# VectorE instead of GpSimd multiplies the first two groups' expert activations with the gate rows, and the places of the tasks between the scan steps are laid out anew

**Profiler page.** One profiled execution on the slowest core, in us unless ns is written; L12 is line 12 of the kernel. 1 busy time (PEld: TensorE's weight loads), 2 busy tenths in 40 slices (PEclk: granted clock), 3 DMA queues, 4 the chain that ended last, 5 costly groups with the idle time before them and its releaser, 6 DMA issues. The chain is left out here.

```text
span 190.2 us, 3070 instructions
## 1 busy us (share of the span) xinstructions
PE 156.5 (82%) x953; PEld 135.6 (71%) x953; DVE 158.8 (83%) x289; ACT 118.8 (62%) x254; POOL 111.8 (59%) x122
## 2 busy tenths in 40 slices
PE   6979959444990788969999897728999989999993
PEld 6859956323760758959988797616889988889982
DVE  5656999999929999999999999999679998313465
ACT  2364899997139997895999844897027343316410
POOL 2002199989436469786799978619998970104000
PEclk9996996997569555996999999985999999999999
DMA  2794998323930604532836461495335017010001
GB/s 68 224 307 138 212 345 306 116 55 68 305 135 22 190 24 145 189 112 87 274 120 187 133 199 58 97 271 189 124 104 159 3 35 244 0 52 7 0 0 57
DMA packets 19474, 25.48 MB, mean 134 GB/s; under 512 B 2730, under 2 KB 9858, under 8 KB 19458
## 3 DMA queue, kind: packets, MB, share of 16 engines
q1 hardware_dynamic: 18946, 25.13, 43.1%
q10 hardware_dynamic: 512, 0.16, 0.4%
HBM read 24.08 MB, written 1.20 MB: 133 GB/s over the span
## 5 line engine op out<-in xcount | busy, mean ns | idle before, releaser
L336 POOL TENSOR_TENSOR hc<-hst,c_bc 128x512 f32<-128x512 f32 x63 | 79.6, 1287 | 20.8 <-DVE hst L852 18.3
L852 DVE TENSOR_TENSOR_SCAN hst<-decay,bank 128x512 f32<-128x512 f32 x64 | 75.3, 1200 | 3.7 <-issue 3.7
L667 ACT ACTIVATE decay<-delta,aneg 128x255 f32<-128x255 f32 x128 | 52.0, 493 | 3.5 <-DVE delta L821 3.0
L1286 PE MATMUL bank<-w_dn,hid 128*128 128x256 f32 x160 | 38.7, 398 | 4.4 <-POOL hid L494 4.4
L843 DVE TENSOR_TENSOR bank<-bank,b_bc 128x512 f32<-128x512 f32 x64 | 40.7, 679 | 0.1
L1196 PE MATMUL bank<-ident,hc 128*128 128x128 f32 x256 | 38.5, 302 | 1.4 <-POOL hc L336 1.2
L1286 PEld LDWEIGHTS bank<-w_dn,hid 128*128 128x128 f32 x160 | 31.4, 201 | 9.2 <-POOL hid L494 4.8
L1196 PEld LDWEIGHTS bank<-ident,hc 128*128 128x128 f32 x256 | 33.1, 157 | 5.8 <-POOL hc L336 3.0
L1100 PE MATMUL bank<-xfT,w_ups 128*128 128x256 f32 x80 | 24.5, 306 | 1.3 <-ACT hid L637 1.3
L637 ACT ACTIVATE hid<-bank,cols 128x256 f32<-128x256 f32 x40 | 16.5, 471 | 12.7 <-PE bank L1102 12.7
L1102 PE MATMUL bank<-xfT,w_ups 128*128 128x256 f32 x80 | 23.3, 291 | 0.0
(11 more groups left out here) (134 smaller groups left out, 217.9 us busy)
## 6 DMA issues: line engine op xcount, KB each, us to landing
c_bc<-bc_hbm SPq DMA_DIRECT2D x32, 256.0 KB, 3.4
b_bc<-bc_hbm SPq DMA_DIRECT2D x31, 256.0 KB, 4.0
w_up<-gate_hbm SPq DMA_DIRECT2D x12, 256.0 KB, 4.3
x<-in_x_dram SPq DMA_DIRECT2D x2, 512.0 KB, 4.7
w_up<-in_L_ffn_w_dram SPq DMA_DIRECT2D x2, 512.0 KB, 6.1
w_dn<-in_L_ffn_w_dram SPq DMA_DIRECT2D x1, 1024.0 KB, 8.9
out_dram<-x SPq DMA_DIRECT2D x8, 128.0 KB, 2.0
ctx_nat<-in_ctx_dram SPq DMA_DIRECT2D x2, 128.0 KB, 2.3
```

Of the source, the lines that this page charges most:

```text
L336: return engine.tensor_tensor(chunked(hc[:, i % NP, :]), chunked(hst[:, i % NH, :]), both(c_bc[:, i // 2 % NC, i % 2, :]), ALU.mult)
L667: nc.scalar.activation(decay[:, i % NA, c, 1:L], delta[:, g, c, 1:L], ACT.Exp, scale=aneg[:, c, n:n + 1]).then_inc(s_decay, 1)
L852: nc.vector.tensor_tensor_scan(hst[:, i % NH], decay[:, i % NA].rearrange("p c l -> p (c l)"), p_dbu[i % 2][:], 0.0, ALU.mult, ALU.add).th ...
L1286: last = nc.tensor.matmul(o, hid32[:, p, col:col + P], w_dn[:, j, :], start=(t == 0 and h == 0 and p == 0) or (own and (t == 0 or e == NE ...
```

**Starting point.**

| | before |
|---|---|
| median of 3 runs | 191.69 us |
| span of the profiled execution | 190.2 us |
| VectorE busy | 158.8 us (83%) |
| TensorE matmul busy | 156.5 us (82%) |
| ScalarE busy | 118.8 us (62%) |
| GpSimd busy | 111.8 us (59%) |

**Computes.**

```python
# layer 1, for each of 4 batch rows
x1 = einsum('ed,bld->bel', in_proj_w, ctx)
u = silu(causal_conv4(x1, conv_w) + conv_b)
dt_lo, Bm, Cm = split(einsum('ke,bel->bkl', x_proj_w, u))
delta = softplus(dt_proj_w @ dt_lo + dt_proj_b)
for t in range(256):                      # state: 256 channels x 16
    state = state * exp(delta_t * A) + (delta_t * u_t) * B_t
    y_t = sum_n(state * C_t)
x = x + swapaxes((y + D * u) * silu(layernorm(x)))
# layer 2
xf = layernorm(x)
gates = softmax of the top 2 of xf @ gate_w, 0 elsewhere     # 8 experts
h = gelu(xf @ w1[e] + b1[e])
routed = sum_e gates[:, e] * (h @ w2[e] + b2[e])
shared = gelu(xf @ shared_w1 + shared_b1) @ shared_w2 + shared_b2
x = x + routed + shared
```

**Change tried.**

`GP` goes from 2 to 0: the eight multiplies with gate rows of groups 0 and 1 leave GpSimd's program, and VectorE's takes them at the new places of its gating tasks. On all engines but SyncE most tasks get new places between the scan steps, in the setup, in the groups' feed-forward layers and in the last one; no other operation is added or removed.

```diff
-        GP = 2
+        GP = 0
...
-        FFN = 61
+        FFN = 78
... (GpSimd)
-                if r == 1:
+                if r == 2:
                     token_rstd(g)
...
-                if k == 4:
                     up_low(2)
+                if k == 5:
                     up_low(3)
... (ScalarE)
+                if r == 2:
+                    norm_scale(g)
                 if r == 3:
-                    norm_scale(g)
+                    xfT_out(g)
+                    nc.scalar.preload_act_table_set("gelu_and_others")
+                    xfT_low(g)
                 if r == 4:
-                    xfT_out(g)
-                    xfT_low(g)
-                    nc.scalar.preload_act_table_set("gelu_and_others")
+                    logits_out(g)
                     gelu(g, 0)
-                    logits_out(g)
-                if r == 6:
                     gelu(g, 1)
                     gelu(g, 2)
+                if r == 6:
                     gatesT_out(g)
...
-                if 4 < k % STEPS <= 7:
-                    k = k // STEPS * STEPS + 4
+                if 3 < k % STEPS <= 7:
+                    k = k // STEPS * STEPS + 3
                 return min(2 * k + NA, limit)
...
-                if k == 3:
-                    rows_out(1)
+                if k == 4:
                     softplus(1)
-                    sz_turned(2)
                 if k == 5:
+                    sz_turned(3)
+                if k == 6:
                     dt_rows(2)
+                if k == 7:
+                    dt_rows(3)
+                if k == 8:
                     rows_out(2)
-                    sz_turned(3)
-                if k == 7:
                     rows_out(3)
-                if k == 8:
-                    dt_rows(3)
... (VectorE)
-                if (r, at) == (2, 0):
+                if (r, at) == (2, 2):
                     residual(g)
-                if (r, at) == (2, 2):
                     norm(g)
...
-                if (r, at) == (10, 2):
+                if (r, at) == (9, 1):
                     gating(g, 1)
-                if (r, at) == (13, 0):
+                if (r, at) == (9, 2):
                     gating(g, 2)
+                if (r, at) == (10, 1):
                     gating(g, 3)
-                if (r, at) == (14, 2):
+                if (r, at) == (11, 0):
                     gating(g, 4)
... (TensorE)
                 if (r, at) == (8, 2):
                     down(g, 0)
+                    biases(g)
                     down(g, 1)
+                if (r, at) == (9, 1):
                     down(g, 2)
-                if (r, at) == (9, 0):
+                if (r, at) == (10, 0):
                     down(g, 3)
-                if (r, at) == (9, 2):
-                    biases(g)
-                if (r, at) == (11, 0):
+                if (r, at) == (10, 2):
                     down(g, 4)
...
+                if (k, at) == (2, 0):
+                    project(2)
...
-                if (k, at) == (4, 1):
-                    project(2)
                     transpose_sz(2)
-                if (k, at) == (5, 0):
+                if (k, at) == (5, 2):
                     dt_project(1)
-                if (k, at) == (5, 1):
                     transpose_sz(3)
+                if (k, at) == (6, 1):
+                    project(3)
+                if (k, at) == (8, 2):
                     dt_project(2)
-                if (k, at) == (7, 0):
-                    project(3)
```

More of the change, by code:

```diff
@@ L496, in ffn @@
             def ffn(g, r):
-                if r == 1:
+                if r == 2:
                     token_rstd(g)
+                if r == 3:
+                    gating(g, 1)
+                if r == 4:
+                    gating(g, 2)
                 if r == 5:
                     gate_shares(g)
-                if r == 7:
-                    gating(g, 1)
-                    gating(g, 2)
+                if r == 8:
                     gating(g, 3)
-                if r == 9:
+                if r == 15:
                     gating(g, 4)
@@ L509, in ffn_last @@
                 g = G - 1
-                if r == 52:
+                if r == 47:
                     token_rstd(g)
-                if r == 60:
+                if r == 55:
                     gate_shares(g)
@@ L521, in setup @@
                     up_low(1)
-                if k == 4:
                     up_low(2)
+                if k == 5:
                     up_low(3)
-                if k == 11:
+                if k == 12:
                     b2_low()
@@ L692, in ffn_last @@
                     norm_scale(g)
+                if r == 1:
                     xfT_out(g)
+                if r == 4:
                     xfT_low(g)
+                    nc.scalar.preload_act_table_set("gelu_and_others")
+                if r == 5:
                     logits_out(g)
-                if r == 1:
-                    nc.scalar.preload_act_table_set("gelu_and_others")
+                if r == 9:
                     gelu(g, 0)
+                if r == 12:
                     gelu(g, 1)
-                if r == 14:
+                if r == 16:
+                    gelu(g, 2)
+                if r == 20:
                     gatesT_out(g)
-                if r == 17:
-                    gelu(g, 2)
-                if r == 18:
+                if r == 45:
                     gelu(g, 3)
-                if r == 54:
+                if r == 68:
                     gelu(g, 4)
             def ahead(k):
-                limit = DS * sum(k >= first for first in (0, 8, 13, 14))
+                limit = DS * sum(k >= first for first in (0, 8, 13, 16))
                 if k < STEPS:
                     return min(4 * k + 4, 2 * k + NA, limit)
-                if 4 < k % STEPS <= 7:
-                    k = k // STEPS * STEPS + 4
+                if 3 < k % STEPS <= 7:
+                    k = k // STEPS * STEPS + 3
                 return min(2 * k + NA, limit)
@@ L733, in setup @@
                     dt_rows(1)
+                if k == 2:
                     sz_turned(0)
-                if k == 2:
+                    sz_turned(1)
+                    rows_out(1)
+                    sz_turned(2)
+                if k == 3:
                     bias_high()
-                    sz_turned(1)
-                if k == 3:
-                    rows_out(1)
+                if k == 4:
                     softplus(1)
-                    sz_turned(2)
                 if k == 5:
+                    sz_turned(3)
+                if k == 6:
                     dt_rows(2)
+                if k == 7:
+                    dt_rows(3)
+                if k == 8:
                     rows_out(2)
-                    sz_turned(3)
-                if k == 7:
                     rows_out(3)
-                if k == 8:
-                    dt_rows(3)
                 if k == 9:
                     softplus(2)
-                if k == 12:
+                if k == 11:
                     softplus(3)
@@ L989, in setup @@
                     norm_z_offset(0)
+                if (k, at) == (1, 0):
+                    up_high(1)
                 if (k, at) == (1, 1):
-                    up_high(1)
-                if (k, at) == (1, 2):
                     norm_z_offset(1)
@@ L995, in setup @@
                     up_high(2)
-                if (k, at) == (5, 1):
+                if (k, at) == (4, 0):
                     up_high(3)
@@ L1001, in setup @@
                     drive_factor(1)
-                if (k, at) == (12, 2):
+                if (k, at) == (12, 1):
                     softplus_end(2)
-                if (k, at) == (13, 1):
+                if (k, at) == (15, 1):
                     softplus_end(3)
@@ L1010, in ffn @@
             def ffn(g, r, at):
-                if (r, at) == (1, 2):
+                if (r, at) == (1, 1):
                     finish_y(g)
-                if (r, at) == (2, 0):
+                if (r, at) == (2, 2):
                     residual(g)
-                if (r, at) == (2, 2):
                     norm(g)
@@ L1040, in ffn_last @@
                     finish_y(g)
-                if (r, at) == (5, 2):
+                if (r, at) == (1, 1):
                     residual(g)
                     norm(g)
-                if (r, at) == (6, 1):
+                if (r, at) == (1, 2):
                     norm_offset(g)
-                if (r, at) == (17, 1):
+                if (r, at) == (11, 2):
                     top2(g)
-                if (r, at) == (31, 1):
+                if (r, at) == (40, 0):
                     pick(g)
-                if (r, at) == (34, 1):
+                if (r, at) == (44, 0):
                     gate(g)
-                if (r, at) == (34, 2):
+                if (r, at) == (50, 1):
+                    mix(0)
+                if (r, at) == (51, 2):
+                    mix(1)
+                if (r, at) == (52, 0):
                     gatesT_low(g)
```

(78 more changed lines are left out.)

**Forecast.** VectorE was taken to bound the kernel during the scans and TensorE after them. Terms 5.5 - 2.6 - 3.7 = -0.8 us took 191.69 to 190.9 us, stated as 191.0 us for some wait left, range 188.6 to 194.2 us.

**Effect.** The kernel now needs 1.9% more time.

The kernel after the change takes 194.93 us, the median of 4 runs (194.42 to 196.71), against 191.58 us (191.37 to 192.2) before on the same chip: ratio 1.0186, 95% interval 1.0115 to 1.0257. It is slower by about 3.4 us, where 191.0 us was predicted, and it lies above the range (188.6 to 194.2 us). The profiled execution has a span of 193.1 us against 190.2 us.

A forecast was written before the change was run, and what follows sets the result against it.

The forecast's parts named there:

- VectorE bounds the scans, TensorE the last group's layer, and only the first part changes: Whole kernel: VectorE busy 19.90 of 20 us during the scans, TensorE 10.00 of 10 after; tail changes at most 0.5 us.
- Eight multiplies at 686 ns, among the scans, cost 5.5 us: Scans of groups 1 to 3: eight gate multiplies added to VectorE at 686 ns each, 5.5 us added.
- VectorE's wait of 2.6 us for the reciprocal deviation: VectorE waited once for GpSimd, itself held by the gate rows' transfer; forecast to go, 2.6 us given back.
- The setup's wait of 3.7 us: Setup: scan stood while ScalarE awaited a projection before group 1's decays; most expected to go, 3.7 us given back.
- the sum: Whole kernel: 5.5 - 2.6 - 3.7 = -0.8 us, from 191.69 to 190.9 us.
- If some wait is left, 191.0 us: Whole kernel: the summed 190.9 us raised to a forecast of 191.0 us because some wait will be left.
- bad case: Setup's wait only changes releaser and VectorE waits for gate rows; 2.6 us back against 5.5, about 194.6 us; no separate chance.
- The gate rows: VectorE meets them one step after GpSimd's request; a late second group's transfer costs VectorE up to half a microsecond.

**Why the prediction was wrong.**

**The main cause.** The change puts eight multiplies of 128 x 512 elements on VectorE while VectorE is the engine that bounds the kernel. Cut to one column each, they gave back 4.8 us (194.93 to 190.14 us); moved alone, with only the down projections that wait for them moved along, they made the kernel 4.1 us slower (191.67 to 195.77 us, ratio 1.0188). What was to pay for them came back only in part, because the new places made a new wait (4.0 us with what follows it) that is as long as the one they removed (3.7 us); with TensorE's projection that makes it placed one step later, the kernel took 192.16 us, no more than before (ratio 1.0017, 0.9989 to 1.0045).

Point by point:

- *VectorE bounds the scans, TensorE the last group's layer, and only the first part changes.* This held. The stretch from the last product behind the scans to the end is 33.2 us in both kernels.
- *Eight multiplies at 686 ns, among the scans, cost 5.5 us.* The order of size held, the term was made up differently. A multiply that meets nothing takes 0.58 us of VectorE's time from start to start, but one that starts just after a product of GpSimd takes 1.7 us. In the kernel after that happened once (1.77 us at 130.34 us, with GpSimd's product started at 130.30 us), and the eight took 5.8 us; with the multiplies moved and the other tasks left in place it happened three times, and they took 8.0 us and 0.2 us of waiting. The row of before could not show this: its four multiplies run after the scans, when GpSimd has next to nothing to do.
- *VectorE's wait of 2.6 us for the reciprocal deviation, which GpSimd makes for the norm, goes.* This held, and brought more than was counted: also the instruction behind it, 128 x 2 elements that took 1.23 us and then 0.14 us, so 3.7 us there, and 4.2 us with 0.45 us that the same instruction took less in group 1.
- *The setup's wait of 3.7 us goes, because the projection is earlier and the copy of its rows stands behind the decays.* The wait went, but only 2.6 us were won up to group 1's first scans. **This is the step that failed**: it took 3.7 us off the sum and did not ask who else waits for that copy. TensorE does. Group 2's step width projection writes over the bank that holds the rows, so it needs them copied; it was put ahead of step 9's sums, and stood 7.55 us, until ScalarE was through 24 decays. GpSimd, with a ring of five products to be summed, stood 4.29 us, the reciprocal deviation came late, and VectorE lost 2.9 us and 1.1 us: 4.0 us. So this term was 1.4 us of loss and not 3.7 us of gain. With the projection one step later in TensorE's order the wait was gone and the time fell by 2.8 us (194.93 to 192.16 us).
- *If some wait is left, 191.0 us; at worst 194.6 us.* The bad case was that the setup's wait stays and only changes its releaser, and that VectorE waits for gate rows besides. The time, 194.93 us, came out near it, but the mechanism did not: the setup's wait did go, the gate rows cost nothing, and the loss came at a later wait (from 66.8 us) that the text did not name. That the numbers are close is in good part luck: 1.6 us more came back with GpSimd's relief than that case counted (4.2 instead of 2.6 us), and the new wait took 1.4 us more than the setup gave (4.0 against 2.6 us). The range ended at 194.2 us, below the bad case that the text itself had worked out.
- *The gate rows, which VectorE meets one step after GpSimd asked for them, may land late and cost half a microsecond.* By the places it is two steps (`r == 7` and `r == 9`). In the profile of the kernel after VectorE did not wait for them among the scans. With the multiplies moved and the other tasks left in place it waited 0.17 us, and with the multiplies cut to one column 0.73 us.

Two places are not settled. Of the 3.9 us that the profile of after has more between VectorE's first and last product, 0.9 us are spread over small things that were not followed. And whether the 1.1 us of a multiply that is held comes up in every execution is open, as there is only one profile for each kernel. All changed kernels scatter more (2.3 to 3.6 us from the fastest execution to the slowest) than the kernel before (1.4 us over 13), but that does not settle it: with the new places and the gate multiplies on GpSimd it is 3.1 us too.

**What to carry to other kernels.**

An operation moved to the bounding engine cost about its full time there, so it has to be paid by waits of that engine that the same change removes; count each of them, and for each task that is put later, look for all its consumers, on the other engines too, before its wait is taken off the sum. A place that is right depends on the load: with the gate multiplies on GpSimd, the new places made the kernel 7.1 us slower than before (198.72 us against 191.67), and with them on VectorE they made no difference that can be told (ratio to the kernel before 1.0186 with the new places, 1.0188 with the old). And where a worked-out bad case lies outside the range, either the case or the range is wrong.

**What was not expected of the hardware.**

VectorE and GpSimd hold each other up in whole instructions. A multiply on VectorE with both inputs in SBUF took 0.65 to 0.69 us alone and 1.73 to 1.79 us when it started 0.02 to 0.08 us after a product of GpSimd of 1.27 us. The other way round a product of GpSimd took 1.65 us instead of 1.27 when VectorE's multiply had started first (97.54 us and 97.69 us); GpSimd's mean product rose from 1287 to 1328 ns in the kernel after. VectorE's products and scans, which have one input in PSUM, kept their times beside the same products of GpSimd (679 and 681 ns; 1200 and 1205 ns). The profile shows such a hold as a longer instruction and not as idle time: the offset of the norm, 128 x 2 elements, takes 0.14 us or 1.22 us. An instruction with one input can be held too: of VectorE's four casts of 128 x 640 elements from SBUF to SBUF in the kernel before, three took 0.47 to 0.48 us, and the one at 41.39 us, during an operation of GpSimd that ran from 40.59 us for 1.54 us, took 1.09 us.

The Trainium skill says in "SBUF — State Buffer", section "SBUF: two separate sides", that the two engines share a pair of ports, which goes to the one that starts first for its whole instruction, and that on VectorE's side instructions with two SBUF inputs are among those that need it. The traces here agree: 1.79 us against 0.65 us for the same multiply, with 1.27 us for the product ahead of it.
